# Spectral filter taken from the middle chain of a pass into the last chain, one image later

### What is the reference?

```python
x = _L0_conv_ref(x, ...)                 # routed 5x5 depthwise convolution, squeeze and excite, projection; x is (64, 96, 28, 28)
x = x + _L1_conv_ref(_gn(x), ...)        # group norm; windowed attention with the 8 largest kept; two linear layers
t = _to_tokens(x)
t = t + _L2_attn_ref(_ln_t(t), ...)      # the spectral filter, below
t = t + _L2_ffn_ref(_ln_t(t), ...)       # quantised feed-forward, 96 -> 384 -> 96
t = t + _L3_attn_ref(_ln_t(t), ...)      # linear attention, 6 heads
t = t + _L3_ffn_ref(_ln_t(t), ...)       # quantised feed-forward
x = _from_tokens(t, x)

def _L2_attn_ref(x, w1, ..., r, i, rb, ib, w2, ...):
    h = jnp.einsum('bnc,hc->bnh', x, w1)
    h = jax.nn.relu(_bn(h, bn1_gamma, bn1_beta, bn1_mean, bn1_var))
    X = jnp.fft.fft(h, axis=1, norm='ortho')
    rd = jnp.diagonal(r)
    idg = jnp.diagonal(i)
    xr = jax.nn.relu(X.real * rd - X.imag * idg + rb)
    xi = jax.nn.relu(X.imag * rd + X.real * idg + ib)
    y = jnp.fft.ifft(xr + 1j * xi, axis=1, norm='ortho').real.astype(jnp.float32)
    o = jnp.einsum('bnh,ch->bnc', y, w2)
    return _bn(o, bn2_gamma, bn2_beta, bn2_mean, bn2_var)
```

### What does the change do?

The spectral filter (from the product with `wf1` to the inverse) leaves the end of part `b` and opens part `c` of the next pass. It uses PD and PC in place of PC and PB, the sums P and S are overwritten in place (four planes of `spec` in place of six), the shifted residual goes to `xh` in place of `enh`, and both halves of the inverse are added into `xh` by VectorE. In the first half of a pass TensorE has `project` ahead of the transform products, and VectorE has the group's moments ahead of `mix(0)`. The numbered pieces, convolution steps and `expand` calls around it are laid anew on all engines; `expand(0)` to `expand(3)` stand before `rest(13)`, and `rest(15)` to `rest(19)` follow one another at the end with nothing between. The row moves of the next image all go through SyncE's queue; before, ScalarE issued half of them near the pass's end. ScalarE has four table loads written out in a pass, before one. The diff, cut to its core:

```diff
@@ -332,8 +331,8 @@
 
 
 
-            turns = [("C", 0), ("E", 4), ("E", 5), ("C", 1), ("E", 6), ("E", 7), ("E", 8)] + [("C", q) for q in range(2, 6)] \
-                + [("R", 0)] + [("C", q) for q in range(6, NQUAD)] + [("E", j) for j in range(EARLY)]
+            turns = [("C", 0)] + [("E", j) for j in range(EARLY, UNITS)] + [("C", q) for q in range(1, 5)] + [("R", 0)] \
+                + [("C", q) for q in range(5, 8)] + [("E", j) for j in range(EARLY)] + [("C", 8)]
             turns = [u for u in turns if (nxt if u[0] == "R" or u[0] == "E" and u[1] < EARLY else a)]
 
             def bank(kind, n):
...
@@ -373,19 +372,17 @@
 
                     if a:
                         move_rows(2)
+                        move_rows(4)
                         if b:
                             sp.wait_ge(ready["pw"], 2)
                         move_sums(0)
-                        move_rows(4)
-                        move_sums(1)
-                        move_sums(2)
                     if a and nxt:
                         sp.wait_ge(ready["expand"], UNITS - EARLY)
                         sp.wait_ge(ready["x_shifted"], 1)
                         sp.dma_start(xcur[:], io["x"][bass.ds(i + 1, 1)].rearrange("o c t -> (o c) t"))\
                           .then_inc(ready["x_loaded"], 16)
                     if a:
-                        for q in range(3, 7):
+                        for q in range(1, 7):
                             move_sums(q)
                     if nxt:
                         sp.wait_ge(ready["kern"], EXPERTS)
@@ -395,10 +392,12 @@
                             f0 = (RIN - 1 - s) * K5
                             sp.dma_start(kerg[s::RIN, :, :], kernp[:, :, f0:f0 + ROUT * K5]).then_inc(ready["kerg"], 16)
                     if a:
-                        for q in range(7, NQUAD):
-                            move_sums(q)
+                        move_sums(7)
                     if nxt:
                         move_rows(0)
+                    if a:
+                        move_sums(8)
+                    if nxt:
                         sp.wait_ge(ready["kerg"], 16 * RIN)
                         sp.wait_ge(ready["rows_moved0"], 16 * RIN)
                     if a:
...
-                    conv(10)
-                    excite(0)
-                    expand((4, 5))
-                    excite(1)
-                    conv(16)
-                    rest(0)
-                    project(range(0, 2))
-                    conv(20)
-                    expand((6, 7, 8))
-                    if b:
-
-                        pe.wait_ge(ready["gn_moments"], 1)
-                        pe.matmul(PB[0:C, 0, 0:2], cst["group"][:], mv[:], start=True, stop=True)\
-                          .then_inc(ready["gn_group"], 1)
-                    conv(28)
-                    if b:
-
-                        pe.wait_ge(ready["gn_out"], 1)
-                        for t in range(NT):
-                            m = pe.transpose(PC[0:TT, t // 4, (t % 4) * C:(t % 4 + 1) * C], v[:, t * TT:(t + 1) * TT],
-                                             cst["ident"][0:C, 0:C])
-                        m.then_inc(ready["v_turned"], 1)
-                    conv(32)
-                    rest(1)
-                    conv(40)
+                    def spectrum(half_c, part):
+
+                        if not c:
+                            return
+                        p = (PD, PC)[half_c]
+                        pe.wait_ge(ready["folded"], 2)
+                        for j in range(NFT):
+                            m = pe.matmul(p[0:C, part, 0:NF], (hE, hO)[part][:, j, half_c * C:(half_c + 1) * C],
+                                          cst["dft"][:, j, part * NF:(part + 1) * NF], start=(j == 0), stop=(j == NFT - 1))
+                        m.then_inc(ready["spectrum"], 1)
+
+                    def projected(part):
+
+                        if not c:
+                            return
+                        pe.wait_ge(ready["mixed"], 4)
+                        for k in range(NFT):
+                            fn = min(FT, NF - k * FT)
+                            for half_c in (0, 1):
+                                m = pe.matmul(PD[0:fn, part, k * C:(k + 1) * C],
+                                              spec[:, 2 * part, half_c, k * FT:k * FT + fn], cst["f_w2"][:, half_c, :],
+                                              start=(half_c == 0), stop=(half_c == 1))
+                        m.then_inc(ready["projected"], 1)
+
+                    def inverse(part):
+
+                        if not c:
+                            return
+                        pe.wait_ge(ready["U"], 4)
+                        for j in range(NFT):
+                            fn = min(FT, NF - j * FT)
+                            m = pe.matmul(PD[0:C, part, 0:NF], U[0:fn, part * NFT + j, :], cst["idft"][0:fn, part * NFT + j, :],
+                                          start=(j == 0), stop=(j == NFT - 1))
+                        m.then_inc(ready["inverse"], 1)
...
-                    if b:
-
-                        pe.wait_ge(ready["xn_t"], 1)
-                        turn_rows(xn_t, "xn")
-                    rest(2)
-                    conv(43)
-                    if b:
-
-                        pe.wait_ge(ready["xn"], 2)
-                        pe.wait_ge(ready["vT"], 2)
-                        for t in range(NT):
-                            if t == 2:
-                                pe.wait_ge(ready["xln_t"], 1)
-                                turn_rows(xln_t, "xln")
-                            k0, kn = window(t)
-                            if t >= 2:
-                                pe.wait_ge(ready["sim"], t - 1)
-                            pe.matmul(PC[0:TT, t % 2, 0:kn], v[:, t * TT:(t + 1) * TT], v[:, k0:k0 + kn],
-                                      start=True, stop=True).then_inc(ready["sims"], 1)
-                            if t == 2:
-                                rest(3)
-                            if t >= 2:
-                                conv(41 + 2 * t)
-                    else:
-                        rest(3)
-                    rest(4)
-                    conv(60)
-                    route(0)
-                    conv(66)
-                    if b:
...
-                        pe.wait_ge(ready["ln_out"], 2)
-                        for t in range(NT + 1):
-                            if t < NT:
-                                turn(t)
-                            if t >= 1:
-                                weigh(t - 1)
-                    rest(5)
-                    if b:
-
-                        pe.wait_ge(ready["enh"], 2)
-                        for n, p in enumerate((PC, PB)):
-                            product(p, cst["l1_w1"][:, n * C:(n + 1) * C], enh[:]).then_inc(ready["l1_h"], 1)
-                    conv(69)
-                    route(1)
-                    rest(6)
-                    if b:
-                        for n in (0, 1):
-                            pe.wait_ge(ready["l1_relu"], n + 1)
-                            m = product(PC, cst["l1_w2"][:, n, :], hs[:, n, :], start=(n == 0), stop=(n == 1))
-                        m.then_inc(ready["l1_y"], 1)
-                    conv(72)
-                    if b:
-
-                        pe.wait_ge(ready["l1_out"], 1)
-                        turn_tokens(PC, xa[:], "fn")
-                    rest(7)
-                    conv(74)
-                    rest(8)
-                    rest(9)
-                    conv(76)
-                    if b:
-
-                        pe.wait_ge(ready["fn_scaled"], 1)
-                        pe.wait_ge(ready["fn_scaled_act"], 1)
-                        turn_back(PB, xt, range(8), "fn")
-                    rest(10)
-                    if b:
-
-                        pe.wait_ge(ready["fn_normed"], 2)
-                        for p, mirrored in ((PC, False), (PB, True)):
...
+                    if c:
+
+                        for p, mirrored in ((PD, False), (PC, True)):
                             for j in range(NFT):
...
+                    excite(0)
+                    conv(10)
+                    expand((4,))
+                    excite(1)
+                    expand((5, 6, 7, 8))
+                    project(range(0, 2))
+                    spectrum(0, 0)
+                    spectrum(0, 1)
+                    spectrum(1, 0)
+                    if b:
+
+                        pe.wait_ge(ready["gn_moments"], 1)
+                        pe.matmul(PB[0:C, 0, 0:2], cst["group"][:], mv[:], start=True, stop=True)\
+                          .then_inc(ready["gn_group"], 1)
+                    spectrum(1, 1)
+                    conv(14)
+                    if b:
+
+                        pe.wait_ge(ready["gn_out"], 1)
+                        for t in range(NT):
```

(316 more changed lines are left out.)

187 lines of the change are left out of this document (82 added, 105 removed).

### Where does the old version spend its time?

How to read it: one execution, slowest core, us unless ns; L and a number is a source line. 1 busy time by engine, 2 the same in 40 slices (tenths; PEclk the granted TensorE clock), 3 DMA queues, 4 the chain that set the end, 5 groups by cost and what they waited for, 6 DMA issues and landing times. The chain is left out here.

```text
span 9008.5 us, 130877 instructions
## 1 busy us (share of the span) xinstructions
PE 7372.5 (82%) x47744; PEld 4711.0 (52%) x47744; DVE 4394.8 (49%) x13285; ACT 3721.7 (41%) x8843; POOL 2543.4 (28%) x2575
## 2 busy tenths in 40 slices
PE   5888888888888888888888888888888888888886
PEld 3555555555555555555555555555555555555554
DVE  2454454554544545545445445455454454454554
ACT  2334444444444444444434444444444444444443
POOL 3222232232232322322323223223223222232230
PEclk9888899999899989998989999899999889999997
DMA  4222223222222222232222222322222222223220
GB/s 83 50 43 56 43 47 57 44 48 54 39 55 44 49 54 45 47 57 38 53 43 50 56 43 47 57 44 49 54 40 54 46 47 56 43 48 56 44 47 6
DMA packets 766806, 437.03 MB, mean 49 GB/s; under 512 B 375793, under 2 KB 753923, under 8 KB 766556
## 3 DMA queue, kind: packets, MB, share of 16 engines
q1 hardware_dynamic: 697122, 380.77, 22.7%
q10 hardware_dynamic: 69632, 55.59, 3.2%
HBM read 25.01 MB, written 19.27 MB: 5 GB/s over the span
## 5 line engine op out<-in xcount | busy, mean ns | idle before, releaser
L1356 POOL TENSOR_TENSOR wmat<-c_diag,kerg 128x320 f32<-128x320 f32 x2304 | 2189.3, 976 | 4601.1 <-PE PA L449 3533.0
L449 PE MATMUL PA<-hR,wmat 128*64 128x196 f32 x23040 | 2462.2, 361 | 434.2 <-PEq L1384 343.4
L449 PEld LDWEIGHTS PA<-hR,wmat 128*64 128x64 f32 x23040 | 1681.9, 148 | 1170.9 <-issue 862.3
L804 ACT ACTIVATE accR<-PA 128x392 f32<-128x392 f32 x576 | 282.9, 491 | 1486.5 <-PE PA L449 1477.5
L645 PE MATMUL PC<-v 96*112 96x308 f32 (+2 forms) x896 | 397.0, 544 | 360.7 <-DVE big L1230 266.4
L823 ACT ACTIVATE accC<-accC,bn 128x784 f32<-128x784 f32 (+1 forms) x320 | 330.3, 1033 | 396.0 <-issue 203.2
L509 PE MATMUL PB<-accC,wps 128*96 128x448 f32 (+3 forms) x1280 | 465.8, 505 | 0.0
L864 ACT ACTIVATE room<-PD 128x784 f16<-128x784 f32 x384 | 312.2, 813 | 300.3 <-PE PD L422 296.8
L478 PE MATMUL PA<-xcur,c_exp_w 96*128 96x392 f32 x1024 | 412.3, 515 | 1.5 <-ACT h1p L810 1.3
L645 PEld LDWEIGHTS PC<-v 96*112 96x112 f32 x896 | 152.8, 213 | 496.1 <-DVE big L1230 300.1
L770 PE MATMUL PB<-c_idft,sq 99*96 99x393 f32 (+1 forms) x1024 | 403.4, 540 | 0.6 <-ACT sq L1022 0.6
(11 more groups left out here) (218 smaller groups left out, 11986.9 us busy)
## 6 DMA issues: line engine op xcount, KB each, us to landing
hR<-h1p SPq DMA_DIRECT2D x768, 212.0 KB, 5.4
accC<-accR SPq DMA_DIRECT2D x512, 196.0 KB, 3.6
hR<-h1p ACTq DMA_DIRECT2D x256, 212.0 KB, 5.7
hR<-h1x SPq DMA_DIRECT2D x512, 53.0 KB, 5.6
kerg<-kernp SPq DMA_DIRECT2D x512, 50.0 KB, 2.4
xcur<-in_x SPq DMA_DIRECT2D x64, 294.0 KB, 5.6
out_dram<-xw SPq DMA_DIRECT2D x64, 294.0 KB, 2.6
accC<-accR SPq DMA_DIRECT2D x128, 98.0 KB, 2.6
```

The lines of the kernel that those rows point to most:

```text
L449: ins = pe.matmul(PA[64 * t:64 * t + 64, bank("C", q), p % 2 * CW:(p % 2 + 1) * CW], wmat[:, p % WSLOTS, t, dx].rearrange("p c r -> p (c r ...
L804: A(accR[:, n % ASLOTS, :], src, ACT.Identity).then_inc(ready["kept"], 1)
L1356: m = gp.tensor_tensor(wmat[:, p % WSLOTS, t], cst["diag"][:].unsqueeze(1).unsqueeze(3).to_broadcast([128, K5, GC, ROUT]), taps.unsqueeze( ...
```

### How long did it take before?

| what | value |
| --- | --- |
| measured, median of 3 runs | 8996.04 us (8948.47 to 9013.68) |
| the profiled execution's own time | 9010.29 us |
| its span in the profile | 9008.5 us |
| mean granted TensorE clock, share of full | 0.896 |
| PE busy | 7372.5 us (82%), 47744 instructions |
| PEld (weight loads) busy | 4711.0 us (52%) |
| DVE busy | 4394.8 us (49%) |
| ACT busy | 3721.7 us (41%) |
| POOL busy | 2543.4 us (28%) |
| DMA packets, moved | 766806, 437.03 MB, mean 49 GB/s |

### What happened to the run time?

The edit cost 4.4% of the run time.

The kernel after takes 9374.92 us (median of 4 runs, 9366.1 to 9399.25), the kernel before 8985.57 us (median of 4): ratio 1.044, 95% interval 1.0396 to 1.0485. It is slower by 389 us, about 6.1 us for each of 64 images.

The account below looks back on a forecast made before the run. With TensorE busy for 82% of the span, time was to move only with its filled waits and the clock; terms were summed to near plus 0.4 us a pass, 25 us over 64 passes: 9020 us, range 8690 to 9320.

Parts of the forecast that it names:

- minus 7: Per pass: window-score waits, about 4.2 us, and ScalarE's issuing of row moves at the end, 3.19 us, go away.
- minus 2: Per pass: TensorE's waits for the linear layers shorten by about 2 us.
- plus 4.5: End of the pass: 4 to 5 us more idle, as the pieces there lose their filler.
- plus 5: Mid-pass: a new wait of about 4 to 6 us for the first feed-forward's token scaling.
- plus 1: Per pass: small waits for the mixing add 1 us.
- the wait for the scores: Window scores wait for VectorE's sum over the next image; removing this was to save about 4.2 us a pass.
- a new wait in the middle: First feed-forward's scaling stands behind VectorE's replacement of the largest scores; TensorE waits about 4 to 6 us.
- the linear layers' wait: TensorE's waits for the linear layers were to shorten by about 2 us a pass.
- a gain at the end that was none: At the end of a pass, row-move issues leave ScalarE, claimed to save 3.19 us.
- lost filler: Inverse product and expansions leave the pass's end; four convolution steps remain as cover, 4 to 5 us more idle.
- the mixing: Small waits of TensorE for the mixing were to add 1 us a pass.
- the stretches of low clock: Over the pass, episodes of low clock were to change their places and hardly their number.

### Why was the prediction wrong?

It forecast 9020 us, a time within 1%, with a range up to 9320 us; measured were 9374.92 us against 8985.57 us, 4.4% slower. Its own terms (minus 7, minus 2, plus 4.5, plus 5, plus 1 us a pass) add up to plus 1.5 us and not to the plus 0.4 us that it went on with; that would have been some 9090 us, still 280 us short. Its largest chance, 0.39, was on slower by over 1%.

**The main cause.** The change took TensorE's filter work away from the end of the pass, where the second feed-forward's chain and the row moves take their time anyway, and put it into the first half, where TensorE hardly waits and most of the time of such work is paid. For the inverse products this is measured: with three quarters of them left out, the kernel before becomes 155 us slower (8958.79 to 9114.19 us), so in their old place they cost less than nothing; the kernel after becomes 225 us faster (9374.92 to 9150.25 us), 3.5 us a pass for some 4.2 us of matmuls. With these matmuls in, the two kernels are 389 us apart; without them, 36 us. In the traces the loss shows as TensorE's idle time, 1636.0 us before and 1997.6 us after, at the same busy time.

**Right: the wait for the scores goes.** The prediction took 4.2 us a pass for the sum over the next image that held VectorE. It went, and so did a second wait in front of the scores, for `v`: 266.4 + 94.2 us in all, 5.6 us a pass.

**Right: a new wait in the middle.** It foretold 4 to 6 us where the first feed-forward's token scaling stands behind the replacement of the largest scores. In one pass read, TensorE waits 5.71 us there, and 0.91 us more for the quantised copy. With the scaling ahead of the replacement the kernel took 9253.59 us, 121 us less.

**Right: the linear layers' wait.** It gave 2 us a pass back; the wait for their result, `x`, fell from 174.1 to 27.9 us, 2.3 us a pass.

**Wrong: a gain at the end that was none.** The prediction took off 3.19 us a pass for ScalarE's issues of row moves, beside 4 to 5 us of lost filler. In the kernel before those issues ran beside an inverse product of 2.81 us, so TensorE's wait behind them was 1.88 us in one pass and 0.25 us in the next. In a kernel with the filter in its new place and expansions back at the end of the pass, splitting the moves again between SyncE and ScalarE raised TensorE's wait for ScalarE's evictions from 124.7 to 258.1 us: the price exists, but the filter's work had hidden it. So the two terms did not come out at 4.5 lost and 3 gained. From the turn of the tokens to the next pass TensorE waited 8.7 us before (7.7 us in the next pass) and 11.7 us after, 3 to 4 us more. That stretch did get shorter, 25.7 us before and 19.6 us after (4104.94 to 4124.49), but some 7.3 us of filter products and 3.2 us of expansions had been taken out of it: by these rows, over four of these ten microseconds had cost nothing there.

**Wrong: two turnarounds put at nothing.** Behind the linear layers, the last norm's turn back now waits 254.8 us instead of 80.2 us, and the linear attention's products 121.2 us instead of 4.5 us, 4.6 us a pass together. VectorE's router stood in front of that norm's statistics; with the router behind the norm the wait fell to 113.8 us and the kernel took 9290.7 us, 84 us less.

**Undersized: the mixing.** 1 us a pass was given; the projected products wait 184.4 us against 40.9 us, 2.2 us a pass.

**The clock.** The prediction held that the stretches of low clock would change place and not number. The mean granted clock fell from 0.896 to 0.876, but mostly where TensorE was idle, as the equal busy times show, so the step was near enough for the time. What it missed is what the filter's work at the end did for the clock: without three quarters of the inverse the clock fell some 10 us earlier in the pass read, and was 0.858 instead of 0.896 over the span. The inverse products were then busy for 248.7 us less, TensorE as a whole for 55.6 us less, so its other matmuls took some 190 us longer. By the Trainium skill (TensorE: Matmul & The Clock Gate, section "What's actually happening") the clock has two levels and goes by how busy TensorE has lately been; the windows agree, with 1.00 while products run and 0.50 behind them.

**What is not settled.** That the rest of the filter (the transform products above all) behaves as the inverse products do is not shown: it was not measured in both places. The order around the filter also carries a part. Two changes of VectorE's order and convolution steps moved to the waits bring the kernel with the filter in its new place to 9147.94 us, 227 us less, still 1.8% above the kernel before. There its idle time is below that of the kernel before (1564.4 against 1636.0 us), and its busy time is 208.0 us above (7580.5 against 7372.5 us) on the same matmuls, at a mean clock of 0.862. The 227 us of the order and the 353 us by which the inverse products set the two kernels apart (389 less 36) come to more than the loss: the two overlap, and a share for each alone cannot be given. How much another order could win was not tried.

### What carries over to other kernels?

Before work is moved, ask what it costs where it stands: matmuls beside a chain of other engines can be free, or even pay for themselves by holding TensorE's clock, and they are paid nearly in full in a stretch that TensorE bounds (3.5 of 4.2 us a pass here). Leaving the work out in its old place measures that price in one run. And every turn through statistics, root and scaling (about 4.5 us here, from the end of the turn to the start of the turn back, with nothing in front) needs its cover counted one by one, with all that stands ahead of it in VectorE's order.

### What did the runs show of the hardware?

Less work made the kernel slower: with three quarters of the inverse products left out at the end of the pass (768 matmuls fewer in the trace), it took 155 us more.

Filled waits are not won in full. Two changes of VectorE's order and convolution steps moved into waits took idle time from 1997.6 to 1564.4 us (433 us), and 213.8 us of it came back as longer matmuls, the same 47744, at a mean clock of 0.862 instead of 0.876. In the stretch behind the middle wait the clock stayed at 0.50 while TensorE was busy for 5.11 of 6 us. Windows of that run (start:end and us; busy PE, PEld, DVE, ACT, POOL with instructions; granted clock, DMA share, GB/s):

```profile
4090.40:4096.40 6.00, 2.80 (x18) 1.58 (x18) 5.72 (x23) 4.43 (x11) 0.68 (x1) 0.78 0.00 0
4096.40:4102.40 6.00, 5.11 (x24) 2.03 (x22) 4.98 (x9) 4.16 (x9) 2.28 (x2) 0.50 0.12 33
4102.40:4108.40 6.00, 5.98 (x39) 4.58 (x36) 1.06 (x3) 1.36 (x8) 0.00 (x0) 0.58 0.12 33
```

VectorE's selection of the probabilities, the same 448 instructions on the same shapes, took 238.6 us before and 372.0 us after. Its median went from 468 to 1184 ns. In the kernel after it runs beside GpSimd's matrix building:

```profile
4055.61 4.68 POOL L1399 TENSOR_TENSOR wmat<-c_diag,kerg 128x320 f32<-128x320 f32 x4 [0.57 <-PE PA L448]
...
4056.86 2.30 DVE L1350 SCALAR_TENSOR_TENSOR big<-big 112x308 f32<-112x308 f32 x2
```

Two instructions in 2.30 us, where one takes 0.47 us in the kernel before (median). The Trainium skill (SBUF — State Buffer, section "SBUF: two separate sides") has a pair of ports that VectorE, with two inputs in SBUF, and GpSimd hold one at a time; the slowed instructions here are of that kind, and their 1.15 us each are near the 1.17 us of each of GpSimd's beside them. No run here took the two apart to show that this is the cause. No wait of TensorE was put down to it in the kernel after.
